# Attention block with routed experts: an unrolled program with the first half of the queries first, q and k projected feature-major, and the first batch's expert stage placed under the attention

## What was changed

The loop is written out for all eight groups, and one list (`ORDER`) gives the order in which everything passes through the PSUM ring. The first half of the queries (10 fills) goes first in each group. Chunks 2 and 3 of the front (batch 1) move into group 0. q and k are projected feature-major, with a second projection by weights whose feature pairs are exchanged, so that the rotation is two products and a sum without transposes. Group 0's stacks are made by matmuls with a selection matrix instead of a store to DRAM and a load. The normalisations `xh` go from VectorE to ScalarE. Batch 0's chunks 0 and 1 of the expert stage go into groups 4, 5 and 7; 12 of the 16 token tiles of expert outputs are summed by VectorE and four by ScalarE and GpSimd (before: half by each). The 512-column blocks of weighted sums are cut in two of 256.

```diff
+BEFORE = [("small",), ("mod",), ("x", 0), ("q", 0), ("x", 1), ("k", 0), ("v", 0), ("q", 1), ("gates",), ("k", 1), ("v", 1)]
+BEFORE += [("sel", LO, pair, ten) for pair in range(2) for ten in range(2)]
+BEFORE += [("unit", 0, n) for n in range(NLO)]
+BEFORE += [("sel", HI, pair, ten) for pair in range(2) for ten in range(2)]
+BEFORE += [("x", 2), ("unit", 0, 5), ("unit", 0, 6), ("q", 2), ("k", 2), ("mx", 0, LO), ("unit", 0, 7), ("v", 2), ("unit", 0, 8),
+           ("x", 3), ("unit", 0, 9), ("unit", 0, 10)]
+GAP = [("unit", 0, 16), ("unit", 0, 17), ("q", 3), ("k", 3), ("unit", 1, 0), ("v", 3), ("unit", 1, 1), ("mx", 0, HI), ("unit", 1, 2),
+       ("sums", 0, LO), ("unit", 1, 3), ("unit", 1, 4)]
+STAGES_AT = {(4, 2): ("heads", 0), (4, 4): ("wo", 0), (4, 11): ("xt", 0), (4, 12): ("scores", 0), (4, 14): ("choice", 0), (4, 16): ("bias", 0),
+             (5, 2): ("heads", 1), (5, 4): ("wo", 1), (5, 11): ("xt", 1), (5, 12): ("scores", 1), (5, 14): ("choice", 1), (5, 16): ("bias", 1),
+             (7, 12): ("heads", 2), (7, 13): ("wo", 2),
+             (7, 2): ("y", 0, 0), (7, 3): ("y", 0, 1), (7, 6): ("y", 0, 2), (7, 7): ("y", 0, 3),
+             (7, 8): ("y", 1, 0), (7, 9): ("y", 1, 1), (7, 14): ("y", 1, 2), (7, 15): ("y", 1, 3)}
+AFTER = [("xt", 2), ("scores", 2), ("choice", 2), ("bias", 2), ("sums", LAST, HI), ("y", 2, 0), ("heads", 3), ("wo", 3), ("y", 2, 1), ("y", 2, 2), ("y", 2, 3),
+         ("xt", 3), ("scores", 3), ("y", 3, 2), ("choice", 3), ("y", 3, 3), ("bias", 3), ("y", 3, 0), ("y", 3, 1)]
...
+    lo = [[(LO, 0, 256, 512)], [(LO, 0, 0, 256)], [(LO, 1, 128, 512)], [(LO, 3, 384, 512), (LO, 2, 256, 512)]]
+    hi = [[(HI, j, a, a + 256)] for j in range(4) for a in (0, 256)]
+    hi += [[(HI, 4, 256, 512)], [(HI, 4, 0, 256)], [(HI, 5, 128, 512)], [(HI, 7, 384, 512), (HI, 6, 256, 512)]]
...
+                pe.matmul(bank(BANKS[m][0]), wqkv[:, D * ten:D * ten + D], ht[c % 2][:], start=True, stop=True)
+                pe.matmul(bank(BANKS[m][1]), wturn[:, D * ten:D * ten + D], ht[c % 2][:], start=True, stop=True).then_inc(filled, 1)
...
+            def first_stack(hl, pair, ten):
+
+                m = ("sel", hl, pair, ten)
+                claim(m)
+                pe.wait_ge(part3, 2 * hl + ten + 1)
+                pe.wait_ge(sel_ready, 6)
+                for part in range(3):
+                    last = pe.matmul(first_bank(m), sel[:, ten, part, pair, :], parts[0:GH * DK, hl, ten, part, :], start=part == 0, stop=part == 2)
+                last.then_inc(filled, 1)
...
             for u in range(GROUPS):
                 for b in range(BEATS):
+                    for m in ring_at(u, b):
+                        member(m)
+                    score_fill(u, 2 * b)
+                    score_fill(u, 2 * b + 1)
+                    if b in PV_NEXT and u:
+                        weighted_sums(u - 1, PV_NEXT[b])
+                    if b in PV_AT and (u or b > 7):
+                        weighted_sums(u, PV_AT[b])
+                    if u == 0 and b == 4:
+                        for m in GAP:
+                            member(m)
+                            if m in GAP_PV:
+                                weighted_sums(u, GAP_PV[m])
+            for b, m in zip((NB - 3, NB - 2, NB - 1), AFTER[0:3]):
+                weighted_sums(LAST, b)
+                member(m)
+            for m in AFTER[3:]:
+                member(m)
...
+            def standardised(at, t, src):
+                return nc.scalar.activation(xh[:, t, :], src, ACT.Identity, bias=shift[at][:, t:t + 1], scale=rstd[at][:, t:t + 1])
...
+            def turn(c, ten):
+
+                m = (("q", c), ("k", c))[ten]
+                dve.wait_ge(*full(m))
...
+                cols = slice(CHUNK * (c % 2), CHUNK * (c % 2) + CHUNK)
+                nc.vector.tensor_tensor(mcos[:, ten, :], bank(BANKS[m][0]), rope_sb[:, 0, cols], ALU.mult)
+                nc.vector.tensor_tensor(msin[:, ten, :], bank(BANKS[m][1]), rope_sb[:, 1, cols], ALU.mult).then_inc(dve_took, 1)
```

More of the change, by code:

```diff
@@ L36 @@
 NEG = -1.0e30
+LO, HI = 0, 1
 def max_units():
[L47 to L55, removed]
+    lo = [("diag", 0), ("diag", 2), ("wide", 2, 0), ("wide", 3, 1), ("two", 1, 0, 3, 0)]
+    hi = [("full", i, pr) for i in range(4, 8) for pr in (0, 1)]
+    hi += [("diag", 4), ("diag", 6), ("wide", 6, 4), ("wide", 7, 5), ("two", 5, 4, 7, 4)]
+    return lo, hi
@@ L58, in score_fills @@
+LO_UNITS, HI_UNITS = max_units()
+UNITS = LO_UNITS + HI_UNITS
+NU, NLO = len(UNITS), len(LO_UNITS)
 def score_fills():
-    fills, blocks = [], []
-    for c in (1, 0):
+    fills, at = [], {}
+    for c in (LO, HI):
         for j in range(CT * c + 1):
-            blocks.append([(c, j, [(len(fills) + s, 0) for s in range(GH)])])
-            fills += [[(c, j, s, 0)] for s in range(GH)]
+            for s in range(GH):
+                at[c, j, s] = (len(fills), 0)
+                fills.append([(c, j, s, 0)])
@@ L66, in score_fills @@
         j = CT * c
[L67 to L75, removed]
@@ L92 @@
-BEATS = NF // 2
[L93 to L109, removed]
@@ L112, in ring_count @@
[L112 to L134, removed]
+        for s in range(GH):
+            at[c, j + 1, s], at[c, j + 3, s] = (len(fills), 0), (len(fills), 3 * P)
+            fills.append([(c, j + 1, s, 0), (c, j + 3, s, 3 * P)])
@@ new lines, with masks_before @@
+LO_BLOCKS, HI_BLOCKS = weighted_blocks()
+BLOCKS = LO_BLOCKS + HI_BLOCKS
+NB, NBLO = len(BLOCKS), len(LO_BLOCKS)
+LAST_FILL = [max(FILL_AT[c, j, s][0] for c, j, _, _ in block for s in range(GH)) for block in BLOCKS]
+MASKS = [(LO, 0), (LO, 1), (LO, 3), (LO, 2), (HI, 4), (HI, 5), (HI, 7), (HI, 6)]
+NM = len(MASKS)
+assert NF % SB == 0 and NF % PB == 0
+def masks_before(b):
+    need = [MASKS.index((c, j)) for c, j, a, _ in BLOCKS[b] if (c, j) in MASKS and a == max(0, P * j - CHUNK * c)]
+    return max(need) + 1 if need else 0
@@ new lines, in ring_at @@
+def ring_at(u, b):
+    order = [("mx", u, HI)] if b == 1 and u else []
+    order += [("sums", u - 1, HI)] if b == 5 and u else []
+    order += [("mx", u + 1, LO)] if b == 7 and u < LAST else []
+    order += [("sums", u, LO)] if b == 10 and u else []
+    order += [STAGES_AT[u, b]] if (u, b) in STAGES_AT else []
+    return order + [("unit", *what) for what in units_at(u, b)]
+ORDER = list(BEFORE)
+for _u in range(GROUPS):
+    for _b in range(BEATS):
+        ORDER += ring_at(_u, _b) + (GAP if (_u, _b) == (0, 4) else [])
@@ new lines @@
+ORDER += AFTER
+OWN_BANKS = {("small",): (4, 7), ("mod",): (5,), ("x", 0): (6,), ("x", 1): (6,), ("v", 0): (7,), ("v", 1): (7,), ("gates",): (4,),
+             **{("sel", c, pair, ten): (4 + 2 * pair + ten,) for c in range(2) for pair in range(2) for ten in range(2)},
+             ("sums", LAST, HI): (4,), ("heads", 3): (5,), ("wo", 3): (6,), ("xt", 3): (4,), ("scores", 3): (7,), ("choice", 3): (6,),
+             ("y", 3, 2): (4, 5), ("y", 3, 3): (6, 7)}
+RING = [m for m in ORDER if m not in OWN_BANKS]
@@ new lines @@
+BANKS = {m: (2 * (i % 2), 2 * (i % 2) + 1) for i, m in enumerate(RING)}
+BANKS.update(OWN_BANKS)
+ACT_KINDS = ("x", "v", "mx", "gates", "heads", "xt", "choice")
+Y_ACT = ((2, 0), (2, 1), (3, 2), (3, 3))
+Y_DVE = ((0, 0), (0, 1), (0, 2), (0, 3), (1, 0), (1, 1), (1, 2), (1, 3), (2, 2), (2, 3), (3, 0), (3, 1))
+SEL_DVE = (("sel", LO, 0, 1),)
+ACT_TAKES = [m for m in ORDER if m[0] in ACT_KINDS or (m[0] == "sel" and m not in SEL_DVE) or (m[0] == "y" and m[1:] in Y_ACT)]
+DVE_TAKES = [m for m in ORDER if m not in ACT_TAKES]
@@ L137, in rope_tables, with last_user @@
+assert len(set(ORDER)) == len(ORDER) and all(("unit", u, n) in BANKS for u in range(GROUPS) for n in range(NU))
+assert all(("sums", u, c) in BANKS for u in range(GROUPS) for c in range(2))
+def last_user(member, bank):
+    before = [m for m in ORDER[:ORDER.index(member)] if bank in BANKS[m]]
+    return before[-1] if before else None
 def rope_tables():
@@ L315, in store_parts @@
                 b = c // 2
-                for part in range(3):
-                    for ten in range(2):
+                for ten in range(2):
+                    for part in range(3):
                         sp.wait_ge((part1, part2, part3)[part], 2 * c + ten + 1)
@@ L378, in _ @@
-            sp.wait_ge(out_done, 64)
+            store_parts(0)
+            sp.wait_ge(const_done, 4)
+            load_stacks(1, LO)
+            load_maxima(0, LO)
+            store_parts(1)
+            load_stacks(1, HI)
+            load_maxima(0, HI)
+            store_parts(2)
+            load_maxima(1, LO)
+            load_stacks(2, LO)
+            for u in range(1, GROUPS):
+                if u < LAST:
+                    load_stacks(u + 1, HI)
+                load_maxima(u, HI)
+                if u == 1:
+                    store_parts(3)
+                if u < LAST:
+                    load_maxima(u + 1, LO)
+                if u < LAST - 1:
+                    load_stacks(u + 2, LO)
```

(269 more changed lines are left out.)

1102 lines of the change are left out of this document (426 added, 676 removed).

## What the kernel has to compute

```python
mod = (_silu(L0_c) @ L0_wmod).reshape(2, 6, 1, -1)       # sa, ca, ga, sb, cb, gb
h = _layernorm(x) * (1 + ca) + sa
q, k, v = (h @ Wq, h @ Wk, h @ Wv)                       # 16 heads of 8
q, k = _apply_rope(q), _apply_rope(k)
scores = where(causal, q @ k.T / 8 ** 0.5, -inf)         # (2, 16, 1024, 1024)
x = x + ga * (softmax(scores) @ v) @ Wo
h = _layernorm(x) * (1 + cb) + sb
idx = argmax(h @ sign(tile_sigs).T)                      # one expert of 8 per token
x = x + gb * (h @ W[idx] + b[idx])
```

## Baseline

| | before |
|---|---|
| median of 3 runs | 361.04 us (355.48 to 361.6) |
| the profiled execution: its own time, its span | 358.07 us, 356.4 us |
| TensorE (matmul) busy | 285.0 us, 80% |
| VectorE busy | 259.7 us, 73% |
| ScalarE busy | 195.6 us, 55% |
| GpSimd busy | 115.9 us, 33% |
| granted TensorE clock, mean | 0.941 |
| instructions | 7191 |

### Profiler output for the unedited kernel

How to read it: one execution, slowest core, us unless ns; L and a number is a source line. 1 busy time by engine, 2 the same in 40 slices (tenths; PEclk the granted TensorE clock), 3 DMA queues, 4 the chain that set the end, 5 groups by cost and what they waited for, 6 DMA issues and landing times.

```text
span 356.4 us, 7191 instructions
## 1 busy us (share of the span) xinstructions
PE 285.0 (80%) x2238; PEld 118.2 (33%) x2238; DVE 259.7 (73%) x453; ACT 195.6 (55%) x407; POOL 115.9 (33%) x210
## 2 busy tenths in 40 slices
PE   2874555798889988988998988988988788969692
PEld 2763430222322332332332232232233243525340
DVE  4688579878688778877877877877861242695776
ACT  1043420067667857866767766767877754524320
POOL 5194529281510420330420330340150132062441
PEclk9997865679999999999999999999999989989899
DMA  7125584000200110110110110020000000010102
GB/s 217 43 89 178 179 289 151 3 1 3 70 24 3 46 46 3 45 47 1 44 46 1 44 46 1 28 61 1 0 1 2 0 2 0 3 29 0 30 2 60
DMA packets 20794, 16.42 MB, mean 46 GB/s; under 512 B 2554, under 2 KB 20644, under 8 KB 20772
## 3 DMA queue, kind: packets, MB, share of 16 engines
q1 hardware_dynamic: 20624, 15.76, 14.4%
q10 hardware_dynamic: 148, 0.39, 0.3%
HBM read 8.61 MB, written 7.34 MB: 45 GB/s over the span
## 4 chain that ended last, share of the span: by engine, by line
PE 55%; DVE 22%; ACT 11%; issue 6%; DMA 2%; POOL 1%; ACTq 1%; SPq 0%; DVEq 0%; POOLq 0%
PE pv L513 19%; PE st L497 10%; ACT prob L734 9%; DVE pmax L926 8%; PE ring L460 8%; PE ring L467 4%; DVE xh L847 3%; PE st L582 3%; PE ring L582 2%; PE ring L523 2%; DVE stats L818 1%; ACT uo L741 1%; PE ring L540 1%; DVE rot_b L872 1%; DVE x L1047 1%
## 5 line engine op out<-in xcount | busy, mean ns | idle before, releaser
L926 DVE TENSOR_REDUCE pmax<-ring 128x2 f32<-128x1024 f32 (+2 forms) x144 | 170.3, 1221 | 30.5 <-PE ring L460 29.6
L734 ACT ACTIVATE prob<-st 128x512 f32<-128x512 f32 x288 | 152.7, 601 | 70.5 <-PE st L497 70.3
L513 PE MATMUL pv<-prob,vg 128*32 128x512 f32 (+3 forms) x768 | 80.5, 508 | 5.8 <-ACT uo L741 5.8
L497 PE MATMUL st<-qs,ks 51*128 51x512 bf16 (+3 forms) x384 | 73.7, 330 | 14.0 <-ACT prob L734 13.7
L1169 POOL TENSOR_SCALAR_AFFINE_SELECT prob<-prob 128x512 f32<-128x512 f32 x64 | 39.5, 634 | 127.1 <-ACT prob L734 126.7
L460 PE MATMUL ring<-ks,qs 48*128 48x128 bf16 (+2 forms) x640 | 59.5, 276 | 13.2 <-DVE pmax L926 12.8
L460 PEld LDWEIGHTS ring<-ks,qs 48*128 48x128 bf16 x640 | 22.2, 97 | 73.3 <-issue 49.7
L497 PEld LDWEIGHTS st<-qs,ks 51*128 51x128 bf16 x384 | 22.4, 95 | 43.6 <-ACT prob L734 36.5
L513 PEld LDWEIGHTS pv<-prob,vg 128*32 128x32 f32 x768 | 17.3, 110 | 28.8 <-issue 28.1
L467 PE MATMUL ring<-causal_bf,ident_bf 128*128 128x512 bf16 x64 | 21.4, 420 | 5.7 <-DMA ks<-parts_dram 4.0
L1081 POOL TENSOR_TENSOR rstd<-var_eps,mhalf 128x4 f32<-128x4 f32 x8 | 8.2, 1030 | 42.9 <-DVE var_eps L823 42.8
(11 more groups left out here) (120 smaller groups left out, 288.5 us busy)
## 6 DMA issues: line engine op xcount, KB each, us to landing
parts_dram<-parts SPq DMA_DIRECT2D x8, 384.0 KB, 3.1
qs<-parts_dram SPq DMA_DIRECT2D x32, 96.0 KB, 2.2
ks<-parts_dram SPq DMA_DIRECT2D x32, 96.0 KB, 2.2
parts_dram<-parts SPq DMA_DIRECT2D x8, 256.0 KB, 3.0
x_sb<-in_L_attn_x SPq DMA_DIRECT2D x4, 256.0 KB, 3.7
parts_dram<-parts SPq DMA_DIRECT2D x8, 128.0 KB, 2.4
out_x<-x SPq DMA_DIRECT2D x4, 256.0 KB, 2.3
wffn<-in_L_ffn_W SPq DMA_DIRECT2D x1, 512.0 KB
```

What stands on the lines that cost most here:

```text
L497: last = pe.matmul(st[:, n % SB, col:col + CHUNK - off], ks[par][r:r + KROWS, j // CT, s // 2, P * (j % CT):P * (j % CT) + P], qs[par][r:r ...
L513: last = pe.matmul(pv[VW * s:VW * s + VW, off:CHUNK], vg[par][:, j, s, :], prob[:, f % PB, col:col + CHUNK - off], start=(j == 0), stop=(b ...
L734: nc.scalar.activation(prob[:, n % PB, :], st[:, n % SB, :], ACT.Exp, scale=SCALE).then_inc(p_ready, 1)
L926: nc.vector.tensor_reduce(dst, src, AX_X, ALU.max).then_inc(s_free, 1)
```

## Forecast, written ahead of the run

The prediction took TensorE to bound the loop closely (busy 31.3 of 36 us). From 358 us it took 10 for the front, added 3 for the groups, took 27 for the tail and added 7 for batch 0's chunks: 331 us, range 316 to 349.

## Timing with the edit

Run time went up by 5.8%.

The changed kernel took 379.66 us (median of four, 375.67 to 381.07) against 360.88 us of the kernel before (median of four, 355.48 to 361.6), 5.2% more. Executions come in a faster and a slower state, and by those in the faster one alone the ratio is 1.058, with a 95% interval of 1.039 to 1.078. The forecast was 331 us.

A forecast was written before the change was run, and what follows sets the result against it.

The forecast's parts named there:

- batch 0's two chunks give back about 2 us in each of groups 4 and 5 and perhaps 3 in group 7, which has no units: 7 us: Groups 4, 5 and 7: batch 0's inserted expert stage lengthens them by 7 us, set against 27 us saved in the tail.
- Chunks 2 and 3 ... take about 5 back: Group 0: batch 1's projections, v and splits cost about 5 us of some 15 gained, leaving a net front gain of 10.
- The step's other half: Group 0: second half's fills start at about 62 us with ten fills done, so the group ends some 15 us earlier.
- About 30 us for one serial chain and the last sums, 27 saved: Tail after the attention: only chunks 2 and 3 remain, taking about 30 us instead of 57, so 27 us saved.
- The groups with nothing inserted: Steady groups: hardly any gain; halved blocks of weighted sums add half a us a group, 3 us in all.
- The strongest way to a loss: All groups: inserted pieces wait for slow VectorE or ScalarE, 32 us each instead of 28.2, near 362 us; slower had chance 0.05.

## Review

### Why the prediction was wrong

The forecast was 331 us, with a chance of 0.05 for slower; the changed kernel took 379.7 us, 5.2% more than the 360.9 us before. Against the profiled execution (380.5 us) the terms of the sum missed by 28.4 us for batch 0's expert stage under the attention, 15.8 for the front and 12.3 for the tail, and by 7.1 the other way for the other groups.

**The main cause.** VectorE sums the experts' products of two token tiles at a time, and a pair of tiles holds both slots of the PSUM ring until its last sums. So TensorE's products (1.9 to 3.6 us for each tile) and VectorE's sums (3.7 us for a pair) stand in turn. Put into the attention, this stops the fills as well (the blocks of scores whose exponents ScalarE takes), since TensorE works in a fixed order: group 7 took 51.5 us from its first to its last fill instead of 30.4. With the two slots holding four experts of both tiles each, so that one comes free after eight sums, the kernel took 364.1 us with the same products and the same sums, 15.6 us less. That is most of the loss: the kernel before took 361.8 us beside it, and the ranges of the two overlap (358.4 to 365.7 and 355.3 to 363.5), so which of them is faster is not settled. The kernel before did not have this turn: its products passed through six PSUM banks with four experts of one tile in each, VectorE gave a bank back after eight sums, and behind its attention no matmul waited for a sum. The Trainium skill ("Perfetto Trace Analysis", Optimizing Tensor Performance, Matmuls) says that independent groups of matmuls should rotate through different PSUM banks so that the evacuation of one overlaps the next group's matmuls. The run agrees that the overlap is what counts: the changed kernel did rotate through two slots, but its sums read both to the end, and the lost overlap cost 15.6 us.

**The step that failed most: "batch 0's two chunks give back about 2 us in each of groups 4 and 5 and perhaps 3 in group 7, which has no units: 7 us".** They gave back 35.4 us against the kernel before: 14.3 in groups 4 and 5 and 21.1 in group 7. Against the changed kernel with the whole stage behind the attention it is 43.2: 16.2 in groups 4 and 5 and 27.0 in group 7. The step took missing units (the blocks of scores whose maxima VectorE takes) for slack. With the stage out of the attention, group 7's fills took 24.5 us, and TensorE was busy for 22.4 of 24.9 us of it: 2.5 us of slack. The eight products cost 8 x 1.91 = 15.3 us of TensorE at the full clock, and 24.5 + 15.3 = 39.8 us is about what group 7 took (38.3 us) once the waits for the sums were gone. The other 13 us of its 51.5 are those waits and the clock: granted 0.84 on average, against 0.96 without the waits and 1.00 where half of the sums were left out. The rows show its two levels, 2.4 and 1.2 GHz, in the products of one tile at 1.93 and 3.61 us; three of the four times that it fell in group 7, TensorE had waited for the sums. The Trainium skill ("TensorE: Matmul & The Clock Gate", Part 1) has the engine's clock at half rate when it has been idle. The trace agrees, with a granted clock of 0.50 behind each of these three waits (1.6, 2.7 and 2.9 us of idle TensorE).

**Groups 4 and 5.** With heads, projection, norm, routing and bias of one chunk in each, they took 34.1 and 36.6 us; without, 27.7 and 26.8 us. Group 4 is 7.2 us longer than group 3, which has nothing inserted. TensorE's busy time is 4.3 us longer there (24.1 to 28.4) and VectorE's 4.0 (22.7 to 26.8). Most of the other 3 us TensorE waited, for VectorE's maxima (2.6 us, 0.3 in group 3) and for ScalarE's normalisation (1.2 us, none in group 3).

**"Chunks 2 and 3 ... take about 5 back" (the front).** They took 18.4 us: without batch 1's front, group 1's first fill came at 86.7 us instead of 105.1. The step set 5 us against what is 15.3 us of TensorE's busy time by itself (79.7 us up to group 1's first fill with batch 1's front, 64.4 without), and chunk 2's projections stand ahead of group 0's maxima in TensorE's fixed order, at the lower clock, and chunk 3's in the gap of group 0 while ScalarE has no fill. So the second half's fills, forecast for about 62 us, began at 80.8 us (65.4 without batch 1's front). The first fill did come 13.3 us earlier than before, but group 1's came 5.8 us later. The step's other half held: without batch 1's front group 0 ended 12.6 us earlier than before, where 15 had been forecast.

**"About 30 us for one serial chain and the last sums, 27 saved" (the tail).** The stretch from the last fill to the end took 44.5 us, against 59.2 before: 14.7 saved. The step misread its row: the transposes at 334.0 us are the last chunk's (chunk 3's), not chunk 2's. Chunk 2's stand at 317.7 us, and from there the kernel before took 38.7 us to the end, where 30 us were counted for chunks 2 and 3. The transposes of chunk 2, in the kernel before, the changed kernel and the one with the slots given back by halves (start, length, what):

```profile
317.68 1.11 PE ring L548 x4
```
```profile
336.60 0.87 PE ring L592 x4
```
```profile
325.26 0.64 PE ring L592 x4
```

From there to the end they took 38.7, 42.2 and 38.7 us. So two chunks cost behind the attention what they had cost before, once the slots came free by halves; the changed kernel has two turns of sums there and a granted clock of 0.83.

**What held.** The groups with nothing inserted hardly changed: groups 1 to 3 together 2.8 us less, group 6 1.3 less, where 0.5 us more for each had been allowed. Which part of the change brings this was not tried. The strongest way to a loss, as the prediction put it (each inserted piece a wait for a slow answer), was the mechanism; its size was spread over all groups (32 us each) where it belongs to those with inserted pieces (34.1, 36.6 and 51.5 us).

**Is the place of the stage the loss?** Not by itself. With the whole stage behind the attention the changed kernel took 385.8 us, because products and sums stand in turn there as well: 91.5 us behind the last fill, 83.8 with the slots given back by halves. That order behind the attention was made for the experiment and is not the old one (59.2 us), so it bounds the gain of the move only roughly, at 6 us with the turns and at 13 without. Why it is so much longer than the old one even without the turns stays open: the change also gave VectorE the sums of 12 of the 16 tiles instead of half of them, and sent nearly all products through the ring's two slots instead of six banks, and neither was put back alone.

### What to carry to other kernels

Before work is moved under a busy stage, work out that stage's time without the parts that are said to be missing: an engine that is busy for nine tenths of it has little room, and moved work costs nearly its full time there (13.8 of 15.3 us here, with the waits gone). Count slots, not only busy times: if the consumer holds every slot of a ring until its last read, producer and consumer take turns, and in a fixed order everything behind them waits too. Let the unit that is given back be half of what the consumer holds; the same work in the same banks was 15.6 us faster for it. Before a row is used as the end of a stage, count which repetition it is: a fourth set of transposes read as the third made the tail's forecast too short.

### What the runs showed of the hardware

Leaving out half of the sums saved 13.0 us in group 7, though the sums left out on its chain are about 5.6 us (three times half of 3.72). TensorE's idle time there fell by 5.7 us (from 9.4 to 3.7). The rest, 7.3 us, is its busy time for the same 252 matmuls (from 42.7 to 35.4), at a granted clock of 0.84 with the full sums and of 1.00 with half of them. Some 1.7 us of these 7.3 (half of the 3.4 us from 285.6 to 289.0 us) belong to the one low stretch that stands behind no wait for the sums. So the lower clock of the matmuls that follow a wait cost about as much here as the waiting itself.
